# A multiply of the sums moved to GpSimd and one comparison a pass moved to VectorE in a graph attention layer

## The diff under test

GpSimd multiplies the sums by the shares right behind its share, and VectorE's multiply at group 8 is gone. In the chunks that are neither the first nor the last, group 3 joins the groups in which ScalarE leaves one more block to VectorE.

```diff
         def scalar_blocks(g, h, first=False, last=False):
             if first:
                 return B if h == 0 or g % 4 < 3 else B - 2
-            return B - g % 2 - (g in (7, 11)[:1 + (h % 3 == 0)]) if not last else B if g == 0 else B - 1
+            return B - g % 2 - (g in (3, 7, 11)[:2 + (h % 3 == 0)]) if not last else B if g == 0 else B - 1
...
@@ GpSimd, shares(p)
                 nc.gpsimd.tensor_tensor(out=share[:, :, :], in0=w, in1=rden[:, :].unsqueeze(2).broadcast_to([P, T, 2]),
                                         op=ALU.mult).then_inc(share_done, 1)
+                pool.wait_ge(share_done, p + 1)
+                u4 = sums4()[:, :, :, 0:O]
+                nc.gpsimd.tensor_tensor(out=u4, in0=u4, in1=share[:, :, :].unsqueeze(3).broadcast_to([P, T, 2, O]),
+                                        op=ALU.mult).then_inc(wu_done, 1)
@@ VectorE
-            def weigh(p):
-
-                dve.wait_ge(share_done, p + 1)
-                u4 = sums4()[:, :, :, 0:O]
-                nc.vector.tensor_tensor(out=u4, in0=u4, in1=share[:, :, :].unsqueeze(3).broadcast_to([P, T, 2, O]),
-                                        op=ALU.mult).then_inc(wu_done, 1)
...
-                            if g == 8:
-                                weigh(p)
```

## The computation

```python
# x: 8192 x 256, adj: 8192 x 8192 (about 0.2% ones), W: 4 x 256 x 64, a: 4 x 128
xt = einsum('ni,hio->hno', x, W)
src = einsum('hnf,hf->hn', xt, a[:, :64])
dst = einsum('hnf,hf->hn', xt, a[:, 64:])
e = leaky_relu(src[:, :, None] + dst[:, None, :], 0.2)
e = where(adj > 0, e, -inf)
h_prime = einsum('hij,hjf->hif', softmax(e, axis=2), xt)
out = layernorm(x + h_prime.transpose(1, 0, 2).reshape(8192, 256))
```

## The kernel as it stood

| | |
|---|---|
| time, median of 3 runs | 2035.49 us (2035.22 to 2035.89) |
| the profiled execution: its own time, its span | 2035.59 us, 2033.7 us |
| PE busy | 1968.4 us, 97% |
| VectorE busy | 1963.5 us, 97% |
| ScalarE busy | 1948.6 us, 96% |
| GpSimd busy | 190.3 us, 9% |
| the chain that ended last: ScalarE's L573, PE's L1094 | 64%, 19% |
| granted TensorE clock, mean | 0.993 of full speed |

### Its profile

How to read it: one execution, slowest core, us unless ns; L and a number is a source line. 1 busy time by engine, 2 the same in 40 slices (tenths; PEclk the granted TensorE clock), 3 DMA queues, 4 the chain that set the end, 5 groups by cost and what they waited for, 6 DMA issues and landing times.

```text
span 2033.7 us, 74695 instructions
## 1 busy us (share of the span) xinstructions
PE 1968.4 (97%) x33296; PEld 1944.3 (96%) x33296; DVE 1963.5 (97%) x2070; ACT 1948.6 (96%) x1954; POOL 190.3 (9%) x180
## 2 busy tenths in 40 slices
PE   7768999999999999999999999999999999999997
PEld 5668999999999999999999999999999999999997
DVE  3999999999999999999999999999999999999888
ACT  4897999999999999999999999999999999999996
POOL 0200000000100001000010001010010001001000
PEclk9989999999999999999999999999999999999999
DMA  9999999888989887889898988989897898854221
GB/s 350 358 356 372 309 276 262 258 222 238 270 234 260 269 262 237 238 254 287 236 262 235 277 242 239 267 231 297 234 263 232 257 263 263 234 148 127 86 55 43
DMA packets 289934, 498.59 MB, mean 245 GB/s; under 512 B 133008, under 2 KB 142224, under 8 KB 289616
## 3 DMA queue, kind: packets, MB, share of 16 engines
q1 hardware_dynamic: 285408, 477.96, 79.0%
q0 software_dynamic: 4080, 15.73, 2.2%
q10 hardware_dynamic: 128, 0.13, 0.0%
HBM read 438.83 MB, written 25.56 MB: 228 GB/s over the span
## 4 chain that ended last, share of the span: by engine, by line
ACT 67%; PE 19%; DVE 7%; issue 4%; DMA 3%; SPq 0%; POOL 0%; DVEq 0%; ACTq 0%; POOLq 0%
ACT big L573 64%; PE acc L1094 19%; DMA raw<-in_adj_dram 2%; DVE big L786 1%; DVE big L807 1%; ACT big L625 1%; DVE big L813 1%; DVE AT L781 1%; ACT big L631 1%; DMA v_parts<-big 1%; DMA AT<-in_x_dram 0%; DVE nat L714 0%; PE acc L1024 0%; SPq L386 0%; PE acc L1135 0%
## 5 line engine op out<-in xcount | busy, mean ns | idle before, releaser
L1094 PE MATMUL acc<-big 128*128 128x130 f16 x32448 | 1854.3, 220 | 17.1 <-DVE big L813 11.0
L1094 PEld LDWEIGHTS acc<-big 128*128 128x128 fp8e4 x32448 | 1849.3, 98 | 21.9 <-issue 21.9
L573 ACT ACTIVATE big<-big,d_all 128x1024 int8<-128x1024 f32 x1720 | 1821.4, 1222 | 14.3 <-PE acc L1094 14.3
L807 DVE SCALAR_TENSOR_TENSOR big<-big,AT 128x1024 uint32<-128x1024 uint32 x508 | 616.4, 1214 | 19.2 <-ACT big L573 17.2
L813 DVE SCALAR_TENSOR_TENSOR big<-AT,big 128x1024 uint32<-128x1024 uint32 x508 | 617.5, 1216 | 2.7 <-DVE big L807 0.5
L724 DVE TENSOR_SCALAR big<-raw 128x4096 uint8<-128x4096 int32 x112 | 256.1, 2287 | 0.0
L793 DVE TENSOR_SCALAR big<-big,d_all 128x1024 uint8<-128x1024 f32 x312 | 228.3, 744 | 0.0
L517 POOL TENSOR_TENSOR wden<-big,ab 128x16 f32<-128x16 f32 x31 | 73.1, 2358 | 821.2 <-DVE big L835 810.9
L1054 PE MATMUL acc<-big 128*128 128x256 f32 x256 | 60.6, 392 | 16.6 <-DVE AT L781 16.6
L731 DVE SCALAR_TENSOR_TENSOR big<-big 128x512 uint32<-128x512 uint32 x112 | 76.3, 681 | 0.0
L1054 PEld LDWEIGHTS acc<-big 128*128 128x128 f32 x256 | 48.6, 194 | 27.0 <-DVE AT L781 20.6
(11 more groups left out here) (73 smaller groups left out, 383.7 us busy)
## 6 DMA issues: line engine op xcount, KB each, us to landing
raw<-in_adj_dram SPq DMA_DIRECT2D x252, 1024.0 KB, 8.5
big<-v_parts SPq DMA_DIRECT2D x512, 260.0 KB, 7.8
v_parts<-big SPq DMA_DIRECT2D x16, 1040.0 KB, 8.4
big<-s_rows SPq DMA_DIRECT2D x32, 512.0 KB, 7.2
AT<-in_x_dram SPq DMA_DIRECT2D x16, 512.0 KB, 8.8
big<-in_x_dram POOLq DMA_DIRECT2D x8, 1024.0 KB, 9.8
out_dram<-big POOLq DMA_DIRECT2D x7, 1024.0 KB, 12.0
AT<-in_adj_dram SPq DMA_DIRECT2D x4, 1024.0 KB, 14.5
```

The lines of the kernel that those rows point to most:

```text
L573: return nc.scalar.activation(signs(0 if first else 1, h, g)[:, :, b, :], rows0 if first and h == 0 else sq[:, h % 2], ACT.Sign, bias=dfla ...
L807: nc.vector.scalar_tensor_tensor(out=w, in0=w, scalar=EDGE[g % 2], in1=edges(c, g), op0=ALU.bitwise_and, op1=ALU.bitwise_and).then_inc(pos ...
L1094: return nc.tensor.matmul(acc[:, k, o:o + 2 * VO], m[:, t // 2, b, t % 2 * P:(t % 2 + 1) * P], Vr[:, v:v + 2 * VO], start=opens, stop=Fals ...
```

## Timing with the edit

Change in run time: +1.2%.

The kernel went from 2035.69 us to 2060.34 us (2059.64 to 2060.96, 4 runs): ratio 1.0121, interval 1.0107 to 1.0134, 24.65 us slower. The profiled execution's span is 2058.6 us.

A forecast was written before the change was run, and what follows sets the result against it. ScalarE was taken as the bound before, VectorE after. With a hold of twice 1.14 us a pass, a chunk costs 232 + 9.1 = 241.1 us, 38 us more over six; nearly that, and perhaps 3 us in the first chunk: 2070 us, 2034 to 2086.

The forecast's parts named there:

- ScalarE sets the pace before: Middle chunks: ScalarE is tightest at 100% of 234.7 us, VectorE within 1 us; losing 4.2 us, ScalarE no longer sets the pace.
- VectorE's own work: Second to seventh chunk: a multiply less, about 1.1 us, and a comparison more, 0.66 us: 1.9 us less, near 232 us.
- a hold out of the trace of before: Behind GpSimd's multiply, VectorE's masks and comparisons wait, as GpSimd's 16-element share took 1.09 us, held by a VectorE operation.
- the size of the hold: Each pass: once VectorE's 1.14 us costs 11 us over six chunks, twice costs 38 us; nearly the second taken.
- The first chunk: The first chunk of four passes may add 3 us.
- The last chunk: The last chunk has slack on VectorE.
- The step that failed: Six middle chunks, were there no hold: VectorE would set the pace and they would gain 11 to 16 us.
- the branch on the other side: GpSimd's multiply slips between VectorE's operations without holding them, giving 2022 us; faster had chance 0.19.

The follow-up runs named there:

- the half one: Against the kernel with the whole change, GpSimd multiplies only the first 64 of each pair of sums, the other half staying unweighted: 2037.02 us.

## Looking back

### Why the prediction was right, and which of its terms were off

The main cause, measured: GpSimd's multiply of 1024 elements a lane holds VectorE, which is full in a middle chunk, for 1.5 to 1.65 us a pass: the VectorE operations behind it take that much longer. With the change, but without any multiply, the kernel took 2026.59 us; with it 2060.34 us. The comparison that VectorE took over is the other part: with it back on ScalarE, and the multiply still on GpSimd, the kernel took 2046.19 us, 14.2 us less.

- The prediction said that ScalarE sets the pace before, that VectorE follows within 1 us a chunk, and that the change takes the pace from ScalarE. Right: in a chunk of 234.70 us ScalarE was busy for 234.70 us, VectorE for 233.67, and after the change ScalarE was idle for 6.1 of 237.96 us and VectorE never.
- It said that VectorE's own work would fall to about 232 us a chunk, by a multiply's pitch (the distance between two starts) of 1.1 us less and a comparison's of 0.66 us more. Right: with the change, but without the multiply, VectorE was busy for 232.00 us.
- It read a hold out of the trace of before, where GpSimd's 16-element operation took 1.09 us and ended with VectorE's mask operation, and expected it the other way round too. Right on both: that operation took 0.22 us where it started ahead of the mask, and behind the multiply two comparisons took 3.05 us instead of 1.42, and a mask operation 2.43 us instead of 1.22. With the multiply alone on GpSimd and the comparison back on ScalarE the kernel was still 10.4 us slower, the comparisons' mean at 894 ns instead of 744. The Trainium skill, "SBUF — State Buffer", section "Who interferes with whom", says that a VectorE instruction with two SBUF inputs, or in a mode that uses both ports, and a GpSimd instruction that reads SBUF cannot run at once, and that the one that comes first keeps the other out for the whole instruction. The trace agrees in direction, for the mask with its two inputs and for the comparison with its one; whether the comparison ran in such a mode, and which port it is, no run here shows. In size the hold of 1.5 to 1.65 us was a little shorter than the multiply, which took 1.90 us at its shortest.
- The step that was too large is the size of the hold, and by it the forecast was some 10 us too high. Once to twice VectorE's own 1.14 us was allowed, and nearly the second taken: 2070 us, with 3 us for the first chunk, asks some 2.0 us a pass. Measured were 1.5 us by the length of the chunk and 1.65 us by the comparisons, which took 37.1 us a chunk with the multiply and 30.5 without. These 6.6 us on top of about 231.4 us (VectorE's full 235.91 us with the comparison alone moved, less four multiplies of 1.13 us) are 238.0 us, and 237.96 was measured. The six chunks cost 20.6 us, and not the 38 us of twice the multiply. GpSimd's multiply took 1.90 us at its shortest, 1.56 times VectorE's 1.216 us. The Trainium skill, "GPSIMD Engine Reference", section on performance versus the Vector engine, has 1.96 times for a two-input operation of 2048 elements; the measurement here is lower, for 1024 elements with one input repeated, and it decides.
- The first chunk was to add 3 us, and up to the share behind it 3.5 us were added. That is in part luck: that share comes after the first moved comparison, and with the multiply alone moved it was 1.6 us, with the comparison alone 1.5 us. The last chunk was to add nothing and added 0.8 us, in its first pass. Its last two shares are 58.28 us apart before and after, with PE full and slack on VectorE, as the prediction had it.
- The step that failed is in the branch on the other side: without a hold VectorE would set the pace, and the gain would be 11 to 16 us. Without the multiply PE set it, at 233.07 us a chunk with no idle time, and the kernel gained 9.2 us. The prediction read PE as 99.6% busy and gave it no need of its own, though PE needed 233.07 of the 234.70 us. The forecast of 2070 us does not hang on this step.

The halves do not add: the multiply alone costs 10.4 us, the comparison alone (with the multiply back on VectorE) 9.8 us, both 24.65 us. The missing 4.45 us are of the size of VectorE's slack of 1.03 us a chunk (6.2 us in six), which both halves use and the whole has only once; this was not traced further. ScalarE's relief, 4 comparisons a chunk, brought nothing, because the pace passed to VectorE: in the waits of the stretch from 300 to 1900 us, ScalarE's comparisons waited for matmuls for 39.0 us in all, before 6.7 us, and the matmuls waited for VectorE's second mask (L817, before L813) for 25.5 us, before 6.2 us (after, then before; columns: who waited for whom, us in total, times, longest):

```profile
ACT big L577 <- PE acc L1089: 39.0, 61, 1.3
...
PE acc L1089 <- DVE big L817: 25.5, 37, 2.2
```

```profile
ACT big L573 <- PE acc L1094: 6.7, 16, 0.7
PE acc L1094 <- DVE big L813: 6.2, 14, 1.6
```

### What to carry to other kernels

Moving an elementwise operation on SBUF from VectorE to GpSimd need not free VectorE: here, each pass, it took 1.1 us off and put 1.5 to 1.65 us of hold on. GpSimd's multiply stood right behind the share in every run that had it, so whether it would hold less elsewhere is open. The hold shows in the trace only as longer operations of the other engine, so compare the mean of an unchanged group before and after. And where three engines are all above 99%, find each one's own need before handing work around: here ScalarE and VectorE were busy for 234.70 and 233.67 us a chunk and PE needed 233.07, so that relieving the first two could bring no more than 1.6 us.

### What the hardware showed that was not expected

- GpSimd's multiply has a small fixed part: at its shortest 1048 ns for 512 elements a lane and 1902 ns for 1024, by these two 1.67 ns an element and about 0.2 us fixed. The hold on VectorE (0.72 to 0.78 and 1.49 to 1.65 us) is some 0.25 to 0.4 us shorter than the operation. At its median the multiply took longer, 2.27 us, as it often started behind a VectorE operation and waited in its turn.

```profile
L525 POOL TENSOR_TENSOR big<-big,share x31: 1902/2271/2958, 222.4 to 2004.1; 128x1024 f32<-128x1024 f32 x31
```

```profile
L525 POOL TENSOR_TENSOR big<-big,share x31: 1048/1415/2107, 223.5 to 1980.7; 128x512 f32<-128x512 f32 x31
```

(The whole multiply, then the half one; shortest, median and longest ns.)

- A comparison with one input is held as a mask operation with two is: 1.63 us more for the two comparisons behind a multiply, 1.21 us more for the one mask that started 0.56 us behind a multiply.
